# First layer of a graph network: the degree of each node summed from VectorE's destination one-hot, in place of a ones product over bf16 one-hots

## What was changed

- `d1` becomes one scalar_tensor_tensor that writes the same one-hot and also the sum of each of its 32 rows, into `DC`. It now waits until the transposes of four chunks before are done.
- The bf16 copy `ohb` (`half`, ScalarE) and the four bf16 products in `t1` are gone, with TensorE's wait for that copy.
- `p2` gets one fp32 product with one moving column, behind its transposes and ahead of their signal; it moves `DC` to the partitions that `SS` has for this chunk, column 256. ScalarE's copy `e1` takes 257 columns in place of 256.
- `t1` gets one fp32 product: column 256 of `SN`, repeated to 128 columns, as weights, and `I2` as 64 moving columns.

```diff
             def d1(j):
                 k = j.slot(4)
                 wait_pair(e, l_db, j, 16)
-                e.tensor_scalar(ZR[64:KW, k, :], dstb[64:KW, k, :], baseF[64:KW, ds(j.at(), 1)], nid[64:KW, 0:1],
-                                ALU.subtract, ALU.is_equal).then_inc(s_zr, 1)
+                if not j.first(4):
+                    wait(e, s_p2t, j.at(-3))
+                e.scalar_tensor_tensor(ZR[64:KW, k, :], dstb[64:KW, k, :], baseF[64:KW, ds(j.at(), 1)],
+                                       nid[64:KW, 0:1].to_broadcast([W, CH]), ALU.subtract, ALU.is_equal,
+                                       accum_out=DC[64:KW, k, :]).then_inc(s_zr, 1)
...
-            def half(j):
-                k = j.slot(4)
-                wait(e, s_oh, j.at(1))
-                e.copy(ohb[:, k, :, :], oh[:, k, 0:4, :]).then_inc(s_a1, 1)
...
-                e.copy(SN[p, q, :, :], SS[p, 0:256].rearrange("p (a n) -> p a n", a=2)).then_inc(s_e1, 1)
+                e.copy(SN[p, q, :], SS[p, 0:257]).then_inc(s_e1, 1)
...
-            pipeline(e, T, U, D, [(5, e1), (2, a1), (2, masks), (3, half), (5, a2a), (5, a2b), (6, e2)])
+            pipeline(e, T, U, D, [(5, e1), (2, a1), (2, masks), (5, a2a), (5, a2b), (6, e2)])
...
                 for s in range(4):
                     mm = e.transpose(ET[q][:, s * 128:(s + 1) * 128], EE[:, k, 0, s * 128:(s + 1) * 128], ident[:, :])
-                mm.then_inc(s_p2t, 1)
+                e.matmul(SS[2 * q * W:2 * (q + 1) * W, 256:257], IZ[64:KW, :, :].rearrange("p a n -> p (a n)"), DC[64:KW, k, :],
+                         start=True, stop=True).then_inc(s_p2t, 1)
...
             def t1(j):
                 turn(j)
-                wait(e, s_a1, j.at(1))
-                for s in range(4):
-                    mm = e.matmul(TT[:, W * j.slot(2):W * j.slot(2) + W], onesb[:, :], ohb[:, j.slot(4), s, :], start=(s == 0), stop=(s == 3))
-                mm.then_inc(s_t1, 1)
+                e.matmul(TT[:, 0:2 * W], SN[:, j.slot(2), 256:257].to_broadcast([128, 128]), I2[:, :, :].rearrange("p a n -> p (a n)"),
+                         start=True, stop=True).then_inc(s_t1, 1)
```

More of the change, by code:

```diff
@@ L488, in phase_l0 @@
     acc, baseF, tb = v["acc"], v["baseF"], v["tb"]
-    ident, iotaW, nid, onesb = v["ident"], v["iotaW"], v["nid"], v["onesb"]
+    ident, iotaW, nid = v["ident"], v["iotaW"], v["nid"]
     Atab, Btab, MM, MD, DF = v["Atab"], v["Btab"], v["MM"], v["MD"], v["DF"]
@@ L500, in phase_l0 @@
         oh = sbt(ph, "oh", [128, 4, 8, W])
-        ohb = sbt(ph, "ohb", [128, 4, 4, W], BF16)
+        DC = sbt(ph, "DC", [128, 4, 1])
+        IZ = sbt(ph, "IZ", [128, 2, W])
         ST = sbt(ph, "ST", [128, 2, 2, CH])
         BS = sbt(ph, "BS", [128, 2, 2, CH])
-        SN = sbt(ph, "SN", [128, 2, 2, 128])
+        SN = sbt(ph, "SN", [128, 2, 257])
         I2 = sbt(ph, "I2", [128, 2, W])
@@ L525, in phase_l0 @@
         s_r = sem("l_r")
-        s_a1 = sem("l_a1")
         s_p2 = sem("l_p2")
@@ L606, in _ @@
             e.memset(ST[:, :, :, :], 0.0).then_inc(s_i, 1)
-            e.memset(SN[:, :, :, :], 0.0).then_inc(s_i, 1)
+            e.memset(SN[:, :, :], 0.0).then_inc(s_i, 1)
+            e.memset(IZ[:, 1, :], 0.0).then_inc(s_i, 1)
+            e.tensor_copy(IZ[:, 0, :], ident[:, 2 * W:3 * W]).then_inc(s_i, 1)
             halves = ident[:, :].rearrange("p (a h n) -> p a h n", a=2, h=2)
             e.tensor_tensor(I2[:, :, :], halves[:, :, 0, :], halves[:, :, 1, :], ALU.add).then_inc(s_i, 1)
-            e.wait_ge(s_i, 3)
+            e.wait_ge(s_i, 5)
             T = load_T(e, tb, 0)
@@ L718, in e2 @@
                 p = slice(2 * (1 - q) * W, 2 * (2 - q) * W)
-                e.copy(SN[p, q, :, :], SX[p, 0:256].rearrange("p (a n) -> p a n", a=2)).then_inc(s_e2, 1)
-            pipeline(e, T, U, D, [(5, e1), (2, a1), (2, masks), (3, half), (5, a2a), (5, a2b), (6, e2)])
+                e.copy(SN[p, q, 0:256], SX[p, 0:256]).then_inc(s_e2, 1)
+            pipeline(e, T, U, D, [(5, e1), (2, a1), (2, masks), (5, a2a), (5, a2b), (6, e2)])
         @blk.tensor
@@ L754, in halves @@
                 for a in range(2):
-                    t = e.matmul(TT[:, (1 + a) * 2 * W:(2 + a) * 2 * W], SN[:, j.slot(2), a, :],
+                    t = e.matmul(TT[:, (1 + a) * 2 * W:(2 + a) * 2 * W], SN[:, j.slot(2), a * 128:(a + 1) * 128],
                                  I2[:, :, :].rearrange("p a n -> p (a n)"), start=True, stop=True)
```

## What the kernel has to compute

```python
z2 = concat([x[src], x[dst], edge_attr])          # 128 + 128 + 64
e = relu(z2 @ W_pre + b_pre)                      # 206250 x 128
deg = segment_sum(ones, dst)
s = segment_sum(e, dst);  mean = s / max(deg, 1)
sq = segment_sum(e * e, dst)
mx = segment_max(e, dst);  mn = segment_min(e, dst)
# std, scalers of log(deg + 1), two dense layers, residual
```

## Baseline

| | |
|---|---|
| time, median of three | 7366.56 us (7350.64 to 7370.33) |
| profiled execution | 7364.97 us, span 7363.1 us |
| PE / PEld busy | 5385.8 us (73%) / 4057.4 us (55%) |
| DVE / ACT / POOL busy | 4325.8 us (59%) / 2609.6 us (35%) / 3756.9 us (51%) |
| first layer's 2520.00 to 3020.00 us: PE, DVE, ACT, POOL busy | 349.54, 291.54, 207.56, 245.81 us of 500 |
| granted clock there | 0.80 |

### One profiled run, no edit

One profiled execution on the slowest core, in us unless ns is written; L12 is line 12 of the kernel. 1 busy time (PEld: TensorE's weight loads), 2 busy tenths in 40 slices (PEclk: granted clock), 3 DMA queues, 4 the chain that ended last, 5 costly groups with the idle time before them and its releaser, 6 DMA issues. The chain is left out here.

```text
span 7363.1 us, 135125 instructions
## 1 busy us (share of the span) xinstructions
PE 5385.8 (73%) x31642; PEld 4057.4 (55%) x31642; DVE 4325.8 (59%) x13322; ACT 2609.6 (35%) x6777; POOL 3756.9 (51%) x3867
## 2 busy tenths in 40 slices
PE   3777777777767776776878877577777777777774
PEld 3555555555555555543666665456555555555564
DVE  4655555656656655556766665455555555555557
ACT  1444444444444444431322224233333333333335
POOL 3555545555545544411455552566666666666662
PEclk7888787878877877887888887555555555555555
DMA  5333333333333333333111111222222222222222
GB/s 143 99 97 98 97 96 97 100 100 99 101 94 100 101 94 93 96 87 85 35 38 38 39 39 27 42 43 44 43 43 43 43 43 43 43 43 43 43 43 45
DMA packets 531415, 504.32 MB, mean 68 GB/s; under 512 B 328647, under 2 KB 390672, under 8 KB 531023
## 3 DMA queue, kind: packets, MB, share of 16 engines
q0 software_dynamic: 122832, 255.14, 15.6%
q1 hardware_dynamic: 337654, 130.31, 8.3%
q10 hardware_dynamic: 70794, 117.58, 5.0%
HBM read 476.98 MB, written 25.63 MB: 68 GB/s over the span
## 5 line engine op out<-in xcount | busy, mean ns | idle before, releaser
L599 POOL DMA_INDIRECT G<-Atab,ms x1616 | 1563.4, 967 | 1532.5 <-DMA ms<-in_meta 536.3
L1808 POOL DMA_INDIRECT Gt<-TAB,metat x1632 | 1579.9, 968 | 1122.6 <-PE SR L1978 528.1
L1978 PE MATMUL SR<-P,Gt 128*128 128x64 f32 x3264 | 803.8, 428 | 0.0
L1294 POOL DMA_INDIRECT Gc<-XS,metac x560 | 535.7, 957 | 509.9 <-PE Sc L1464 210.0
L696 ACT COPY BS<-BK 128x512 f32<-128x512 f32 x808 | 435.6, 587 | 926.7 <-remote 909.5
L1978 PEld LDWEIGHTS SR<-P,Gt 128*128 128x128 f32 x3264 | 727.1, 328 | 47.8
L657 DVE TENSOR_TENSOR acc<-acc,TT 128x64 f32 (+1 forms) x808 | 181.4, 234 | 917.5 <-PE TT L771 523.9
L736 PE MATMUL Z<-WB,ZR 96*128 96x128 f32 x3232 | 498.8, 299 | 249.1 <-issue 127.1
L800 PE MATMUL SX<-BS,oh 128*32 128x256 f32 x3232 | 582.9, 493 | 51.3 <-ACT BS L696 25.6
L749 PE MATMUL SS<-EE,oh 128*32 128x256 f32 x3232 | 589.0, 483 | 39.9 <-issue 35.4
L736 PEld LDWEIGHTS Z<-WB,ZR 96*128 96x128 f32 x3232 | 446.9, 213 | 267.4 <-issue 226.2
(11 more groups left out here) (285 smaller groups left out, 10258.6 us busy)
## 6 DMA issues: line engine op xcount, KB each, us to landing
mm<-MM ACTq DMA_DIRECT2D x202, 512.0 KB
ZR<-in_eft SPq DMA_DIRECT2D x202, 256.0 KB
Gt<-TAB,metat POOLq DMA_INDIRECT x1632
tb<-DF SPq DMA_DIRECT2D x202, 128.0 KB
G<-Atab,ms POOLq DMA_INDIRECT x1616
dq<-DQ SPq DMA_DIRECT2D x12, 768.0 KB, 6.0
Gc<-XS,metac POOLq DMA_INDIRECT x560
ad<-ADT SPq DMA_DIRECT2D x408, 0.5 KB
```

The costliest lines, as they stand in the source:

```text
L599: e.indirect_dma_start(G[:, k, s, :], None, Atab, bass.IndirectOffsetOnAxis(ap=ms[:, k, s:s + 1], axis=0)).then_inc(l_g[k], 16)
L1294: e.indirect_dma_start(G[:, k, s, :], None, XS, bass.IndirectOffsetOnAxis(ap=meta[:, k, s:s + 1], axis=0)).then_inc(l_g[k], 16)
L1808: e.indirect_dma_start(G[:, k, s, :], None, TAB, bass.IndirectOffsetOnAxis(ap=meta[:, k, s:s + 1], axis=0)).then_inc(l_g[k], 16)
L1978: m = e.matmul(SR[q][:, 0:2 * W], G[:, k, s, 0:128], P[:, q, s * 2 * W:(s + 1) * 2 * W], start=(s == 0), stop=(s == 3))
```

## Timing with the edit

Run time went up by 0.74%.

The kernel with the change takes 7417.04 us (median of ten runs, 7408.21 to 7438.41), the kernel before 7365.9 us (median of ten, 7341.02 to 7389.5): 1.0074 of the time before, 95% interval 1.0057 to 1.0091. It is slower by 51 us. The profiled execution took 7421.38 us with a span of 7419.5 us.

The account below looks back on a forecast made before the run. VectorE and TensorE were both taken to stand near the end of each step; 25 to 60 us of added work, less some 15 us for earlier signal and lost wait, gave 7366 + 24 = 7390 us, 8 in 10 between 7315 and 7450.

Parts of the forecast that it names:

- d1 grows by 0.12 us, and the row sum and the wait add up to 0.1 us, 50 to 90 us of work: VectorE's `d1`: 569 ns becomes 692 ns, row sum and new wait add up to 0.1 us; 50 to 90 us over 404 chunks.
- Half to two thirds of the chunks pay for it, 25 to 60 us: Added work costs time only in chunks bound by VectorE or TensorE's added work, half to two thirds: 25 to 60 us.
- TensorE's instruction count stays, and its work grows by at most 0.1 to 0.2 us a chunk: TensorE: two fp32 products leave four records, replacing four bf16 ones; one wait less, work up at most 0.1 to 0.2 us a chunk.
- ScalarE's cast is off the path: ScalarE's removed bf16 cast, 0.29 us a chunk, is off the path, since ScalarE is idle two thirds of the time.
- The earlier signal gives back some 15 us: TensorE: two records move behind the signal `d4a` waits for; with the lost wait, some 15 us comes off.
- the rival, 0.28 us a chunk: Two TensorE records behind the signal save 0.28 us a chunk, beating VectorE's added work: near 7320 us; faster by over 0.3%: 0.32.
- The new wait of `d1`: VectorE's wait ahead of `d1`: together with the row sum, up to 0.1 us a chunk.

## Review

### Why the forecast had the right side and half of the size

The forecast was 7390 us (7315 to 7450), slower by 24 us; measured were 7417 us, slower by 51 us. The range held the time. That the sum came out as near as this is partly luck, as two terms missed in opposite directions: 80 to 91 us lost where 25 to 60 stood, 35 to 57 us gained where 15 stood. **The main cause is VectorE's one-hot `d1`: as scalar_tensor_tensor it takes 0.743 us in place of 0.569 us on average, 0.17 us more in each of 404 chunks.** With that operation alone changed, without even a row sum, the kernel before took 1.0121 of its time (7446 against 7366 us). TensorE's new way to move and turn the degree (two fp32 products in place of four bf16 ones) gives part of that back: with it alone, on a constant and with `d1` as before, the kernel took 0.9948 of the time before (7323 against 7358 us). The product of VectorE's whole part (`d1` with row sum and wait, 1.0116) and this (0.9948) is 1.0063, within the interval of the change (1.0074, 1.0057 to 1.0091).

The traces show the same for the first layer by itself (one profiled execution each; the last column is, apart from the last steps of the layer's pipeline, some 23 us, work that no edit touched):

| kernel | first to last `d1` | against before | after the last `d1` |
|---|---|---|---|
| before | 3071.3 us | | 4160.9 us |
| after | 3128.5 us | +57 us | 4160.6 us |
| `d1` as scalar_tensor_tensor, no row sum | 3170.9 us | +100 us | 4139.2 us |
| `d1` with the row sum | 3180.2 us | +109 us | 4127.2 us |
| `d1` with row sum and wait | 3168.4 us | +97 us | 4152.9 us |
| `d1` as before, with the wait | 3119.4 us | +48 us | 4167.7 us |
| TensorE's part | 3043.7 us | -28 us | 4147.0 us |
| TensorE's part, ScalarE's copy back | 3049.3 us | -22 us | 4115.9 us |

The time after the last `d1` differs by up to 52 us between these traces. So a difference of two whole times holds some of that, and an agreement to the microsecond of such a difference with a sum would be luck.

Point by point:

- *d1 grows by 0.12 us, and the row sum and the wait add up to 0.1 us, 50 to 90 us of work.* The size held: 0.17 us a chunk on average, 70 us. What it was made of did not. The operation took 743 ns where the same kind over 128 partitions had taken 692 ns, and the row sum was nearly free: its read of 74 ns is seen in the trace as an operation of its own, but in the stretches looked at the next one starts at 0.79 us behind the start of `d1` with it and at 0.78 us without, where it was 0.57 us before.
- *Half to two thirds of the chunks pay for it, 25 to 60 us.* This is the step that failed. The whole of it was paid, and more: 80 us (without the row sum) and 91 us (with it) in the two kernels in which only this operation changed, 100 and 109 us in their traces of the layer, for 70 us of longer operations. The forecast let VectorE's idle time, 3.07 us a chunk, take up a third to a half of the longer operations. The traces say otherwise: idle 3.19 us with the longer operation, 3.17 us with its row sum, 3.08 us after. Most of these idle times end with a product of TensorE (504.6 of 856.4 us ahead of `d4a` before), and by the order of the code that product comes behind TensorE's transposes of the scans, which VectorE makes behind `d1`. Where the engines wait for each other in such a ring, the idle time isn't room: what is put into one engine's stretch moves what the others do behind it. That the ring is closed just so is read from the code; the runs show that the time is paid in full, not by which wait. Why it is more than in full is open too; in these two kernels TensorE's granted clock was lower (0.79 and 0.78, before 0.81).
- *TensorE's instruction count stays, and its work grows by at most 0.1 to 0.2 us a chunk.* The count held: four product records less and four more. The work did not quite: in the steady stretch TensorE is busy for 5.51 us a chunk before, 5.71 us with its part alone, 5.81 us with ScalarE's copy put back beside it, and 5.89 us after, 0.38 us more than before. That this work costs time is not what the runs show: with it alone the kernel was faster.
- *ScalarE's cast is off the path.* Held: with the copy put back, unused, the ratio was 0.9942, without it 0.9948.
- *The earlier signal gives back some 15 us, and the rival, 0.28 us a chunk, would end near 7320 us.* In between: TensorE's part gave 35 us by the medians, under 0.1 us a chunk (57 us with ScalarE's copy put back), of which 28 and 22 us stand in the layer's part of the traces. It is the mis-sized term on the other side. The wait that the last product of `t1` ends went from 504.6 to 306.8 us with that part alone, but the idle time ahead of `d4a` in sum only from 856.4 to 809.2 us, as the part with a remote releaser grew from 341.8 to 479.6 us.
- *The new wait of `d1`.* Alone it cost 0.5% (7399 against 7358 us, interval 0.26 to 0.77%), though the scan two operations behind `d1` waits for the same transposes; the forecast had put it into the 0.1 us that it allowed for row sum and wait together, and by itself it is about that. On top of the longer `d1` it added nothing that could be seen (7450 against 7449 us, each with an interval of some 0.35% to either side). Why it costs in one case and not in the other stays open.

Two things stay open besides. Why TensorE's part gains is not shown to the end: two records fewer ahead of the signal that `d4a` waits for are in keeping with a shorter chunk, but no run moves them alone. And the granted clock in the steady stretch also differs, 0.83 with that part alone (0.83 with the copy too), 0.81 before and after, 0.80 with the wait alone, 0.79 with the longer `d1` alone, 0.78 with the row sum too (means over a stretch in which it changes between its two levels, 1.2 and 2.4 GHz; full speed is 1). From 300 to 3500 us a product of `p4` (the one that picks the last rows) took 473 ns on average with TensorE's part alone, 493 ns before and after, 504 ns with the longer `d1` alone, 508 ns with the row sum too. The Trainium skill ("TensorE: Matmul & The Clock Gate", Part 1: The HAM clock gate) says that TensorE's clock has a slow state and a fast one and that activity brings it to the fast one; by that, products that are spread over longer chunks also get slower, and a loss or a gain would be made larger. The order of the clocks and of the products' times agrees, so each part's size, the 80 us as well as the 35 us, may hold some of that; no run here holds the clock fixed. The net of 51 us needs no difference of the clock: before and after had the same one, 0.81, and the same 493 ns. The other open thing: the kernel after without its wait was not tried, as the four slots that hold the row sums need it.

On the row sum the Trainium skill ("VectorE: DVE Perf Modes", Two Vector instructions with no wait between them) says that an operation which also writes out its accumulator is two instructions. The trace agrees: from 300 to 3500 us it has 382 reads beside 382 operations, at 74 ns each. The Trainium skill ("Vector Engine (DVE) Microarchitecture Reference", Points that are easy to get wrong) also says that this form with two SBUF sources that are not bf16 halves the throughput. The direction agrees here: 743 ns against 569 ns of the tensor_scalar over the same 512 columns is 1.31 times as long, with the accumulator and without. That is not twice, but times at one length of row do not give a throughput.

### What to carry to other kernels

Before an engine's idle time is counted as room, look at what ends it: where it is another engine whose work hangs on this one's last output, what is added can be paid in full, as here (70 us of longer operations, 80 to 91 us of time). A sum along the row that comes with an operation is nearly free, but the change of form that allows it is not; price the form from a row with the same operands. Where a change touches one layer, take its cost from that layer's part of the traces too: here the time behind that part differed by up to 52 us between traces. And of two halves of a change one can gain while the other loses: TensorE's way to turn the degree was worth 0.5%, and a source for the row sums that leaves `d1` as it was was not tried here.

### What the runs showed of the hardware

- scalar_tensor_tensor over 32 partitions and 512 fp32 columns, with a one-element source repeated along the row, took 743 ns (736 to 808), with and without an accumulator; tensor_scalar over the same took 537 ns at the median (536 to 791), 569 ns on average. The same form over 128 partitions, with two full sources and a constant as its scalar, took 692 ns elsewhere in the kernel.
- The read of VectorE's accumulator is recorded with 74 ns; in the stretches compared the next operation started 0.01 us later with it (0.79 against 0.78 us).
- An operation 0.17 us longer on VectorE, which was busy for 60% of the time, cost 80 us over 404 chunks, 0.20 us for each (0.25 us in the layer's part of its trace).
